# A selective scan moved to tiles of four states by 32 channels, with TensorE forming the input products

## The chip, the cores and the metric

The kernel runs on one core of a Trainium2 chip. The metric is the device time of one execution in microseconds; three runs of the kernel before gave 3259.67, 3264.71 and 3269.91, median 3264.71. One further execution was taken with the hardware profiler, and all rows below are from it. Engines are named as in the profile: PE is TensorE, DVE is VectorE, ACT is ScalarE, POOL is GpSimd, SP is SyncE, which here only issues DMAs.

## The reference, cut to what matters

The model is a small language-model tower over 2048 tokens of width 192: two Mamba layers ("tok", 16 states), one Mamba-like layer ("attn", 64 states) and a feed-forward part with attention and routing. The change touches the selective scan of the first three:

```
delta  = softplus(dt @ dt_proj_w + dt_proj_b)            # [t, d], d = 384 channels
deltaA = exp(delta[..., None] * A)                        # [t, d, n], n = 16 or 64 states
dBu    = delta[..., None] * Bm[:, :, None, :] * u[..., None]
h[t]   = deltaA[t] * h[t-1] + dBu[t]                      # the scan over time
y      = einsum('bldn,bln->bld', h, Cm) + u * D
out    = y * silu(res) @ out_proj_w
```

In the kernel B = 1 and all 2048 tokens form one sequence. Everything is float32.

## The kernel before, in words

The program is written by hand, one instruction stream per engine, ordered by semaphores. For each of the three layers (`k` = 0, 1, 2) there is a preparation, a scan stage and an out-projection.

Layout: channels lie on the 128 partitions, in `NJ` = 3 tiles of 128; time is cut in `NC` = 4 chunks of `CK` = 512. `u`, `delta`, `dtu` (delta*u) and `gate` are [128, 3, 2048] tiles in SBUF. PSUM is `bank`, eight banks of 512 float32 columns.

Preparation (lines 1028 to 1093 on PE, 746 to 800 on DVE, 514 to 578 on ACT): normalisation, in-projection, convolution, SiLU, the projection to B, C and dt rows (line 1067; for the third layer dt is a row of its own, line 1073), dt through its own projection (line 1083), softplus in several steps (lines 532, 537, 778 to 780) to `delta`. GpSimd forms `dtu` per chunk (line 425) as soon as a chunk of delta is there. The B and C rows are split in three bfloat16 parts (`split`, line 763) and stacked by DMA (line 358) on 96 partitions, so that a bfloat16 matmul with a selection matrix `sel` spreads one row over all partitions exactly enough.

Scan stage: for each chunk and each state (one step = one state, all 384 channels, 512 times), helper `steps` runs four steps a turn in hardware loops. In a step:

- PE spreads the B row (line 1119) and the C row (line 1123) over 128 partitions and adds the products of three steps earlier into banks 0 to 2 with identity matmuls (`add_up`, line 1106, `LAG` = 3).
- ACT copies both rows to SBUF (lines 590, 605), forms exp(A*delta) for three channel tiles into banks 5 to 7 (line 614) and copies the last column of h to `state` (`carry`, line 584).
- POOL multiplies dtu with B for channel tile 2 (`b_last`, line 434) and, when a step is scanned, h with the C row for all three tiles (line 450).
- DVE multiplies dtu with B for tiles 0 and 1 (`b_times`, line 817) and runs the three scans (line 825) in place in `h_slot`, a ring of four.

There are 4 x (16 + 16 + 64) = 384 steps. After a chunk DVE multiplies the sum with the gate (`take_y`, line 805); after the last, PE runs the out-projections (line 1138) and DVE adds them to the residual (line 850).

Of the kernel before, what the change touches and what calls it, by code (L numbers as in the profile page):

```python
# [13 lines left out]
F32 = mybir.dt.float32  # L14
# [20 lines left out]
STEP0 = (0, NC * TOK_N, 2 * NC * TOK_N, 2 * NC * TOK_N + NC * ATT_N)  # L35
NB = 3
A_LOG_MAX = 85.0
H_SLOTS, C_SLOTS, B_SLOTS = 4, 4, 4
VJ = 2
B_BANK, C_BANK, A_BANK = 3, 4, 5  # L40
OUT_BANKS = ((3, 4), (5, 6), (0, 1), (2, 7))
GATE_BANKS = (0, 0, 3, 0)
LAG = 3
# [25 lines left out]
def build(nc, x, emb, norm_w, w_in, conv_w, conv_b, x_proj, dt_w, dt_b, a_log, d_skip, w_out, ffn, consts, out):  # L69


    with ExitStack() as ctx:
# [13 lines left out]
        c_row = sb("c_row", [P, C_SLOTS, CK])  # L86
        weights = sb("weights", [P, 32 * P // 2 + 2 * 2 * DI])
        sel = weights[0:3 * 32, 0:32 * P // 2].bitcast(BF16).rearrange("p (m k) -> p m k", k=P)
# [7 lines left out]
        a_sb = [sb(f"a{k}", [P, NJ, BLOCK_N[k]]) for k in range(NB)]  # L96
        diag = sb("diag", [P, NJ, P])
        state = sb("state", [P, ATT_N, NJ])
# [39 lines left out]
        h_slot = scratch[:, 3 * L // 2:].rearrange("p (s j t) -> p s j t", s=H_SLOTS, j=NJ)  # L138
# [6 lines left out]
        b_row = scratch[:, 0:B_SLOTS * CK].rearrange("p (s t) -> p s t", s=B_SLOTS)  # L145
# [39 lines left out]
        o_sb = scratch[0:CH, 0:4 * L].rearrange("p (i t) -> p i t", i=4)[:, 0:2]  # L185
        qk_dram = nc.dram_tensor("qk_parts", (2, HEADS, KR, L), BF16, kind="Internal").ap()
# [37 lines left out]
        s_dt_in = sem("s_dt_in")  # L224
# [8 lines left out]
        s_b_bc = sem("s_b_bc")  # L233
        s_c_bc = sem("s_c_bc")
        s_bu = sem("s_bu")
        s_b_row = sem("s_b_row")
        s_bu_pool = sem("s_bu_pool")
        s_c_row = sem("s_c_row")
        s_a = [sem(f"s_a{j}") for j in range(NJ)]
        s_scan = [sem(f"s_scan{j}") for j in range(NJ)]  # L240
# [74 lines left out]

        block = ctx.enter_context(nc.Block())
# [3 lines left out]
        def _(sp):  # L320
# [12 lines left out]
            for k in range(NB):  # L333
# [4 lines left out]
                sp.dma_start(a_sb[k][:], a_log[k].rearrange("(j p) n -> p j n", p=P)).then_inc(s_small, 16)  # L338
# [10 lines left out]
            stacked = 0  # L349
            for k in range(NB):  # L350
                if k:
                    sp.wait_ge(s_gate_in, NC * k)
                sp.dma_start(w_in_sb[:], w_in[k].rearrange("(i p) n -> p i n", i=2)).then_inc(s_win, 16)

                sp.wait_ge(s_split, NC * (k + 1))
                for g in range(max(1, 2 * BLOCK_N[k] // 32)):
                    for part in range(3):
                        sp.dma_start(part_stack(stack, part, g, 0, L),
                                     parts[32 * g:32 * g + 32, part, :]).then_inc(s_stack, 16)

# [36 lines left out]
        SMALL_DMAS = 16 * (2 + NB * 5)  # L397
# [1021 lines left out]
```

## Time and profile before

| | us |
|---|---|
| median of three runs | 3264.71 |
| the profiled execution | 3261.38 |
| its span, first to last instruction | 3259.6 |
| VectorE busy | 2701.9 (83%) |
| TensorE matmul busy | 2515.1 (77%) |
| GpSimd busy | 1915.3 (59%) |
| ScalarE busy | 1821.3 (56%) |
| 1152 scans on VectorE | 1391.9 |
| 384 products with C on GpSimd | 1328.9 |

Busy shares are over the whole span, and the stages differ: the scan stages lie at 154.6 to 463.1, 605.1 to 913.8 and 1068.3 to 2267.5 us, the feed-forward part runs from there to the end, and GpSimd does next to nothing in it. A duration in the profile overlaps the next instruction on the same engine by some tenths of a microsecond, so the distance of two starts says what an instruction costs in a queue. The mean TensorE clock granted was 0.936 of full.

### The profile page before, as it was taken

To read this page: it belongs to the slowest core of one execution; us is meant where nothing else is said; L and a number is where in the kernel's file an instruction comes from. 1 tells how busy PE (TensorE), PEld (TensorE's weight loads), DVE (VectorE), ACT (ScalarE), POOL (GpSimd) and SP (SyncE) were. 2 spreads that over 40 slices of the span, in tenths; PEclk is the share of its full clock that TensorE was granted. 3 is DMA by queue.
4 is the path that set the end of the run, shared out by engine and by line. 5 is a ranking of instruction groups with operands and counts; after the bars stand their busy time and mean duration, and the time that the engine had idled before them with its cause. 6 is when DMAs were issued, how large, how long until landed. Compare 5 with 4: busy or idle time off the path is not lost.

```text
span 3259.6 us, 31976 instructions
## 1 busy us (share of the span) xinstructions
PE 2515.1 (77%) x7674; PEld 920.7 (28%) x7674; DVE 2701.9 (83%) x2874; ACT 1821.3 (56%) x3084; POOL 1915.3 (59%) x841
## 2 busy tenths in 40 slices
PE   5677778677789677777777777777865998999998
PEld 2222232222233222222222222222432222222233
DVE  4799976999957999999999999998565887888621
ACT  2665645666526666666666666665130665666640
POOL 2399970799922999999999999998140000000000
PEclk8799998899998899999999999999775999999999
DMA  2000000000000000000000000000104001000000
GB/s 46 12 0 0 1 0 0 12 0 0 1 0 20 0 0 0 0 0 0 0 0 0 0 0 0 0 0 0 37 31 144 6 10 25 10 10 1 1 0 20
DMA packets 21474, 31.76 MB, mean 10 GB/s; under 512 B 8076, under 2 KB 15247, under 8 KB 21392
## 3 DMA queue, kind: packets, MB, share of 16 engines
q1 hardware_dynamic: 18928, 22.93, 2.6%
q0 software_dynamic: 2464, 7.87, 1.1%
q8 instruction: 36, 0.59, 0.1%
q14 instruction: 46, 0.38, 0.0%
HBM read 17.27 MB, written 11.01 MB: 9 GB/s over the span
## 4 chain that ended last, share of the span: by engine, by line
POOL 40%; PE 28%; issue 19%; DVE 7%; ACT 2%; DMA 2%; SPq 1%; POOLq 1%; ACTq 0%; DVEq 0%
POOL scratch L450 32%; POOL scratch L434 7%; PE bank L1237 6%; PE bank L1266 5%; PE bank L1250 5%; PE bank L1356 2%; PE bank L1138 2%; PE bank L1307 1%; PE bank L1036 1%; DVE region L779 1%; PE bank L1067 1%; DVE region L760 1%; DMA stack<-c_row 1%; PE bank L1212 1%; PE bank L1003 1%
## 5 line engine op out<-in xcount | busy, mean ns | idle before, releaser
L825 DVE TENSOR_TENSOR_SCAN scratch<-bank,state,scratch 128x512 f32<-128x512 f32 x1152 | 1391.9, 1261 | 3.7 <-ACT bank L614 2.4
L450 POOL TENSOR_TENSOR scratch<-scratch,c_row 128x1536 f32<-128x1536 f32 x384 | 1328.9, 3461 | 56.4 <-ACT state L584 56.4
L1106 PE MATMUL bank<-scratch,ident 128*128 128x512 f32 x2304 | 1083.9, 607 | 32.7 <-DVE region L805 23.7
L614 ACT ACTIVATE bank<-region,a 128x512 f32<-128x512 f32 x1152 | 770.0, 692 | 130.1 <-DVE scratch L825 126.7
L915 DVE TENSOR_REDUCE max_part<-bank 128x1 f32<-128x512 f32 x768 | 478.1, 683 | 125.1 <-PE bank L1237 124.8
L1106 PEld LDWEIGHTS bank<-scratch,ident 128*128 128x128 f32 x2304 | 432.2, 194 | 452.9 <-issue 393.9
L590 ACT ACTIVATE scratch<-bank 128x512 f32<-128x512 f32 x384 | 229.3, 597 | 525.3 <-PE bank L1119 499.9
L1123 PE MATMUL bank<-stack,weights 96*128 96x512 bf16 x384 | 151.4, 394 | 456.0 <-ACT c_row L605 456.0
L669 ACT ACTIVATE scratch<-bank 128x1024 f32<-128x1024 f32 x384 | 372.7, 1021 | 227.0 <-PE bank L1266 226.1
L434 POOL TENSOR_TENSOR scratch<-region,scratch 128x512 f32<-128x512 f32 x384 | 494.4, 1288 | 0.0
L817 DVE TENSOR_TENSOR scratch<-region,bank 128x1024 f32<-128x1024 f32 x384 | 458.4, 1194 | 14.0 <-ACT scratch L590 14.0
L313 POOL DMA_DIRECT2D stack<-qk_parts x8 | 5.5, 684 | 413.0 <-ACT scratch L669 413.0
L605 ACT ACTIVATE c_row<-bank 128x512 f32<-128x512 f32 x384 | 227.0, 591 | 0.0
L1237 PE MATMUL bank<-region,stack 96*128 96x512 bf16 x512 | 192.7, 425 | 37.7 <-DMA stack<-qk_parts 33.3
L1123 PEld LDWEIGHTS bank<-stack,weights 96*128 (+1 forms) x384 | 36.8, 96 | 652.1 <-ACT c_row L605 524.5
L1250 PE MATMUL bank<-scratch,region 128*32 128x512 f32 x1536 | 203.8, 607 | 0.4 <-ACT scratch L669 0.4
L1119 PE MATMUL bank<-stack,weights 96*128 96x512 bf16 x384 | 149.8, 390 | 61.1 <-DVE scratch L817 40.5
L422 POOL TENSOR_TENSOR region<-region,scratch 128x1536 f32<-128x1536 f32 x6 | 20.5, 3432 | 251.8 <-ACT scratch L532 251.8
L1266 PE MATMUL bank<-stack,region 99*128 (+1 forms) x512 | 158.0, 395 | 12.0 <-DMA stack<-c_row 11.2
L1036 PE MATMUL bank<-region,weights 96*128 96x512 f32 x288 | 140.1, 648 | 1.1 <-ACT region L543 1.1
L1119 PEld LDWEIGHTS bank<-stack,weights 96*128 (+1 forms) x384 | 37.4, 97 | 256.3 <-issue 195.7
L425 POOL TENSOR_TENSOR region<-region 128x1536 f32<-128x1536 f32 x12 | 48.2, 4019 | 95.4 <-DVE region L780 95.4
(196 smaller groups left out, 1965.7 us busy)
## 6 DMA issues: line engine op xcount, KB each, us to landing
qk_parts<-scratch SPq DMA_DIRECT2D x12, 384.0 KB
qk_parts<-region SPq DMA_DIRECT2D x12, 384.0 KB
stack<-qk_parts POOLq DMA_DIRECT2D x8, 384.0 KB, 3.7
stack<-scratch SPq DMA_DIRECT2D x18, 128.0 KB, 2.4
region<-qk_parts SPq DMA_DIRECT2D x1, 1536.0 KB, 9.4
stack<-qk_parts SPq DMA_DIRECT2D x4, 384.0 KB, 11.9
scratch<-qk_parts POOLq DMA_DIRECT2D x1, 1536.0 KB, 9.6
region<-qk_parts POOLq DMA_DIRECT2D x1, 1536.0 KB, 10.4
```

What stands on the lines that cost most here:

```text
L434: pool.tensor_tensor(h_slot[:, v % H_SLOTS, VJ:NJ], dtu[:, VJ:NJ, ck(c)], b_row[:, v % B_SLOTS].unsqueeze(1).broadcast_to([P, NJ - VJ, CK] ...
L450: pool.tensor_tensor(h_slot[:, i], h_slot[:, i], cr, ALU.mult).then_inc(s_hc, 1)
L590: act.activation(b_row[:, v % B_SLOTS], bn(B_BANK), ACT.Copy).then_inc(s_b_row, 1)
L614: act.activation(bn(A_BANK + j), delta[:, j, ck(c)], ACT.Exp, scale=a_sb[k][:, j, bass.ds(s + i, 1)]).then_inc(s_a[j], 1)
L669: act.activation(p_slot[:, 2 * (kt % 2) + half], bank[:, 2 * half:2 * half + 2, :], ACT.Exp).then_inc(f_p, 1)
L817: dve.tensor_tensor(h_slot[:, v % H_SLOTS, 0:VJ], dtu[:, 0:VJ, ck(c)], bn(B_BANK).unsqueeze(1).broadcast_to([P, VJ, CK]), ALU.mult).then_i ...
L825: dve.tensor_tensor_scan(h_slot[:, i, j, :], bn(A_BANK + j), h_slot[:, i, j, :], state[:, bass.ds(s + i, 1), j:j + 1].rearrange("p a b -> ...
L915: dve.tensor_reduce(max_part[:, m // 4, m % 4:m % 4 + 1], bank[:, 5 + m % MAX_RING, :], AX_X, ALU.max).then_inc(f_mred, 1)
L1106: ins = pe.matmul(bn(j), ident[:], h_slot[:, v % H_SLOTS, j, :], start=first, stop=last, skip_group_check=True)
L1237: pe.matmul(bank[:, 5 + m % MAX_RING, :], q_stack[0:KR, q_cols(c, head, P, qt * P)], k_stack[g % 2][0:KR, head, r * CK:(r + 1) * CK], star ...
L1250: ins = pe.matmul(bank[32 * h:32 * h + 32, 4, :], v_sb[:, kt, HG * g + h, :], p_slot[:, 2 * (kt % 2) + h // 2, h % 2, :], start=kt == 0, s ...
L1266: ins = pe.matmul(bank[:, h, :], k_stack[g % 2][0:KR + 3, h, kt * P:(kt + 1) * P], q_stack[0:KR + 3, q_cols(c, h, CK)], start=True, stop=True)
```

## The change

The scan works on tiles of 4 states x 32 channels. A channel block `j` of 128 channels and four states (`q`) are a quad: four scans (`i` = 0 to 3), each of 128 partitions = 4 states x 32 channels, 512 times. There are 3 x 4 x (4 + 4 + 16) = 288 quads, all written out without hardware loops.

- delta is written to DRAM by SyncE when it is ready, and read back per chunk and channel block so that each group of 32 partitions holds the same 32 channels (`rep`, in the place of delta). ACT's exponential then reads it with a scale per partition and writes to a ring `a_ring` in SBUF, one buffer per `i`.
- dtu is transposed in place by PE and DVE (48 transposes and 12 copies a layer), B comes out of the projection already transposed (`b_turned`: time on the partitions), and ACT makes 128 x 128 diagonals of it (`diag_part`, 16 a quad of states, shared by the three channel blocks). PE multiplies them (`grow`): weights are 128 times x 32 channels of dtu, the moving operand is a diagonal, and the output of each of the four states goes to its own 32 partitions (`tile_position`), so banks 4 to 7 receive delta*u*B.
- the C row is spread by one matmul per four states (`sel` repeats each row over 32 partitions).
- the states are summed by PE with the 128 x 32 matrix `fold`, four products for the four `i`, each into its own 32 partitions of bank `j`.
- DVE only scans, reading the decay from SBUF and the input from PSUM, and multiplies with the gate per channel block. POOL only multiplies h with C, 2048 elements a quad. `H_SLOTS` is 3, `LAG` is 2.

The core of the diff:

```diff
+                for c in range(NC):
+                    sp.wait_ge(s_delta, NC * k + c + 1)
+                    sp.dma_start(rows[:, :, ck(c)], delta[:, :, ck(c)]).then_inc(s_delta_out, 16)
+                sp.wait_ge(s_dtu, NC * (k + 1))
+                sp.wait_ge(s_delta_out, 16 * NC * (k + 1))
+                for c in range(NC):
+                    for j in range(NJ):
+                        if c:
+                            sp.wait_ge(s_a[NN - 1], quad(k, c - 1, BLOCK_Q[k] - 1, j) + 1)
+                        for nn in range(NN):
+                            sp.dma_start(rep[j][ND * nn:ND * nn + ND],
+                                         delta_dram[j * P:(j + 1) * P, ck(c)].rearrange("(i p) t -> p i t", p=ND)).then_inc(s_rep[j], 16)
...
-                            pool.tensor_tensor(h_slot[:, i], h_slot[:, i], cr, ALU.mult).then_inc(s_hc, 1)
+                for x in range(QUAD0[k], QUAD0[k + 1]):
+                    pool.wait_ge(s_c_row, x // NJ + 1)
+                    pool.wait_ge(s_carry, x + 1)
+                    cr = c_row[:, x // NJ % 2, :].unsqueeze(1).broadcast_to([P, NN, CK])
+                    pool.tensor_tensor(h_slot[:, x % H_SLOTS], h_slot[:, x % H_SLOTS], cr, ALU.mult).then_inc(s_hc, 1)
...
+                def diag_part(gq, item):
+                    c, q, _ = place(k, NJ * gq)
+                    nn, b = item // TB, item % TB
+                    act.activation(b_diag(gq, nn)[:, b * P:(b + 1) * P], ident[:], ACT.Copy,
+                                   scale=b_turned[:, TB * c + b, NN * q + nn:NN * q + nn + 1]).then_inc(s_b_diag, 1)
+                def decay(x, i):
+                    ...
+                        act.wait_ge(s_scan[i], x)
+                    act.activation(a_ring[:, i, :], rep[j][:, i, :], ACT.Exp, scale=a_sb[k][:, NN * j + i, q:q + 1]).then_inc(s_a[i], 1)
+                def carry(x):
+                    act.wait_ge(s_scan[NN - 1], x + 1)
+                    act.activation(state[:, q, NN * j:NN * j + NN], h_slot[:, x % H_SLOTS, :, CK - 1], ACT.Copy).then_inc(s_carry, 1)
...
+                def scan(x, i):
+                    dve.wait_ge(s_a[i], x + 1)
+                    dve.wait_ge(s_b[i], x + 1)
+                    dve.tensor_tensor_scan(h_slot[:, x % H_SLOTS, i, :], a_ring[:, i, :], bn(B_BANK + i), state[:, q, g:g + 1],
+                                           ALU.mult, ALU.add).then_inc(s_scan[i], 1)
...
+                def grow(x, i):
+                    ...
+                        pe.wait_ge(s_scan[i], x)
+                    for b in range(TB):
+                        at = c * CK + b * P + ND * i
+                        for nn in range(NN):
+                            ins = pe.matmul(bank[ND * nn:ND * nn + ND, B_BANK + i, b * P:(b + 1) * P], dtu[:, j, at:at + ND],
+                                            b_diag(x // NJ, nn)[:, b * P:(b + 1) * P], start=True, stop=True,
+                                            tile_position=(0, ND * nn), skip_group_check=True)
+                    ins.then_inc(s_b[i], 1)
+                def add_up(x):
+                    pe.wait_ge(s_hc, x + 1)
+                    ...
+                    for i in range(NN):
+                        ins = pe.matmul(bank[ND * i:ND * i + ND, j, :], fold[:], h_slot[:, x % H_SLOTS, i, :], start=q == 0,
+                                        stop=q == BLOCK_Q[k] - 1, tile_position=(0, ND * i), skip_group_check=True)
+                    ins.then_inc(s_ysum, 1)
+                for x in range(first, end):
+                    if x - LAG >= first:
+                        add_up(x - LAG)
+                    if x % NJ == 0 and x + NJ < end:
+                        row_c(x // NJ + 1)
+                    if x + 1 < end:
+                        for i in range(NN):
+                            grow(x + 1, i)
...
+                    for b in range(TB * c, TB * c + TB):
                         for j in range(NJ):
-                            ins = pe.matmul(bn(3, 1), w_x_sb[k][:, j, G:G + 1], u[:, j, ck(c)], start=j == 0, stop=j == NJ - 1)
+                            ins = pe.matmul(bank[:, 3, b % 8 * n:b % 8 * n + n], u[:, j, b * P:(b + 1) * P], w_x_sb[k][:, j, 0:n],
+                                            start=j == 0, stop=j == NJ - 1)
```

## Rows read from the trace of the kernel before

**Rows 1.** Busy time by stretch: each engine's us (instructions), then granted TensorE clock.

```profile
154.60:463.10 308.50, 218.22 (x521) 85.03 (x521) 303.33 (x258) 191.15 (x382) 291.22 (x128) 0.96 0.00 0
1068.30:2267.50 1199.20, 870.38 (x2057) 327.20 (x2057) 1196.88 (x1026) 793.83 (x1533) 1177.74 (x512) 0.99 0.00 0
```

**Rows 2.** Groups: count, busy us, mean ns, idle before; scans of the third stage, line 896.

```profile
L825 DVE TENSOR_TENSOR_SCAN scratch<-bank,state,scratch 128x512 f32<-128x512 f32 x768 | 927.7, 1261 | 1.2 <-ACT bank L614 0.8 <-POOL scratch L434 0.4
...
L896 DVE TENSOR_TENSOR_SCAN scratch<-scratch 128x2048 f32<-128x2048 f32 x1 | 4.4, 4424 | 0.0
```

**Rows 3.** Timeline of a state step: start us, us until the last of xN ends.

```profile
1203.78 0.21 ACT L584 ACTIVATE state<-scratch 128x3 f32 x1
1203.88 0.69 ACT L614 ACTIVATE bank<-region,a 128x512 f32<-128x512 f32 x1
1205.07 3.50 POOL L450 TENSOR_TENSOR scratch<-scratch,c_row 128x1536 f32<-128x1536 f32 x1
1205.69 1.20 DVE L817 TENSOR_TENSOR scratch<-region,bank 128x1024 f32<-128x1024 f32 x1
1206.81 3.63 DVE L825 TENSOR_TENSOR_SCAN scratch<-bank,state,scratch 128x512 f32<-128x512 f32 x3
1208.46 1.34 POOL L434 TENSOR_TENSOR scratch<-region,scratch 128x512 f32<-128x512 f32 x1
1209.68 3.52 POOL L450 TENSOR_TENSOR scratch<-scratch,c_row 128x1536 f32<-128x1536 f32 x1
1210.35 1.20 DVE L817 TENSOR_TENSOR scratch<-region,bank 128x1024 f32<-128x1024 f32 x1
```

**Rows 4.** TensorE: timeline, and a stretch of 0.03 us with its count.

```profile
1204.17 2.74 PE L1106 MATMUL bank<-scratch,ident 128*128 128x512 f32 x6
2601.19 1.07 PE L1250 MATMUL bank<-scratch,region 128*32 128x512 f32 x8
493.73:493.76 0.03, 0.03 (x4) 1.00 0.00 0
```

**Rows 5.** Shorter products: timeline, and the stretch with its clock (0.50).

```profile
2479.82 1.49 PE L1221 MATMUL bank<-weights,region 96*128 96x192 f32 x4
2479.00:2482.00 3.00, 3.00 (x9) 1.73 (x8) 2.38 (x5) 0.33 (x1) 0.00 (x0) 0.50 0.39 154
```

**Rows 6.** ScalarE: timeline of two exponentials, and two groups of other sizes.

```profile
604.32 1.30 ACT L614 ACTIVATE bank<-region,a 128x512 f32<-128x512 f32 x2
L532 ACT ACTIVATE scratch<-scratch 128x1536 f32<-128x1536 f32 x12 | 17.1, 1471 | 0.0
L510 ACT ACTIVATE scratch<-scratch 128x512 f32<-128x512 f32 x5 | 3.1, 629 | 36.0 <-DVE scratch L732 36.0
```

**Rows 7.** Start of the second scan stage: timeline, and the clock around it.

```profile
600.47 1.76 DVE L780 TENSOR_TENSOR region<-region 128x1536 f32<-128x1536 f32 x1
605.11 2.46 DVE L825 TENSOR_TENSOR_SCAN scratch<-bank,state,scratch 128x512 f32<-128x512 f32 x2 [0.80 <-ACT bank L614]
594.70:618.00 23.30, 5.87 (x9) 1.85 (x10) 21.58 (x17) 12.16 (x21) 17.04 (x7) 0.50 0.00 0
```

**Rows 8.** DMA issues with KB and us to landing; SyncE's issue of three.

```profile
stack<-scratch SPq DMA_DIRECT2D x18, 128.0 KB, 2.4
region<-qk_parts SPq DMA_DIRECT2D x1, 1536.0 KB, 9.4
571.39 1.80 SPq L358 DMA_DIRECT2D stack<-scratch  x3
```

**Rows 9.** Very short products: ns min/median/max, first and last start.

```profile
L1164 PE MATMUL bank<-w_router_sb,region x64: 252/354/377, 2331.4 to 2347.9; 96*128 96x4 f32 x64
```

**Rows 10.** End of the first scan stage: timeline.

```profile
461.76 1.28 DVE L825 TENSOR_TENSOR_SCAN scratch<-bank,state,scratch 128x512 f32<-128x512 f32 x1 [0.40 <-POOL scratch L434]
475.63 15.61 PE L1138 MATMUL bank<-region,w_out_sb 128*96 128x512 f32 x36
491.28 1.22 DVE L850 TENSOR_TENSOR resid<-resid,bank 96x1024 f32<-96x1024 f32 x1 [3.93 <-PE bank L1138]
```

More of the change, by code:

```diff
@@ L95, in build @@
         vec_sb = sb("vec_sb", [P, 3, NB, NJ])
[L96 removed]
+        a_sb = [sb(f"a{k}", [P, NT, BLOCK_Q[k]]) for k in range(NB)]
         diag = sb("diag", [P, NJ, P])
[L98 removed]
+        state = sb("state", [P, ATT_N // NN, NT])
         ident = sb("ident", [P, P])
@@ new lines, in carry @@
+                def carry(x):
+                    _, q, j = place(k, x)
+                    act.wait_ge(s_scan[NN - 1], x + 1)
+                    act.activation(state[:, q, NN * j:NN * j + NN], h_slot[:, x % H_SLOTS, :, CK - 1], ACT.Copy).then_inc(s_carry, 1)
+                for item in range(NN * TB):
+                    diag_part(first // NJ, item)
+                for i in range(NN):
+                    decay(first, i)
+                copy_c(first // NJ)
+                for item in range(2 * NN):
+                    diag_part(first // NJ + 1, item)
@@ L846, in _, with take_y @@
-                take_y(NC - 1)
+                for item in range(NJ * NC):
+                    c, j = item // NJ, item % NJ
+                    dve.wait_ge(s_turn, NJ * NC * k + item + 1)
+                    dve.tensor_copy(dtu[:, j, ck(c)], bn(6 + item % 2)).then_inc(s_dtu_turned, 1)
+                def take_y(x):
+                    c, _, j = place(k, x)
+                    dve.wait_ge(s_ysum, x + 1)
+                    dve.tensor_tensor(gate[:, j, ck(c)], bn(j), gate[:, j, ck(c)], ALU.mult).then_inc(s_y, 1)
@@ new lines, in scan @@
+                def scan(x, i):
+                    _, q, j = place(k, x)
+                    g = NN * j + i
+                    dve.wait_ge(s_a[i], x + 1)
+                    dve.wait_ge(s_b[i], x + 1)
+                    dve.tensor_tensor_scan(h_slot[:, x % H_SLOTS, i, :], a_ring[:, i, :], bn(B_BANK + i), state[:, q, g:g + 1],
+                                           ALU.mult, ALU.add).then_inc(s_scan[i], 1)
+                first, end = QUAD0[k], QUAD0[k + 1]
+                for x in range(first, end):
+                    if x - H_SLOTS >= first and place(k, x - H_SLOTS)[1] == BLOCK_Q[k] - 1:
+                        take_y(x - H_SLOTS)
+                    if x >= H_SLOTS:
+                        dve.wait_ge(s_ysum, x - H_SLOTS + 1)
+                    for i in range(NN):
+                        scan(x, i)
@@ L847, in _ @@
+                for x in range(end - H_SLOTS, end):
+                    take_y(x)
                 for c in range(NC):
@@ new lines, in _ @@
+                for item in range(NJ * NC):
+                    c, j = item // NJ, item % NJ
+                    if j == 0:
+                        pe.wait_ge(s_dtu, NC * k + c + 1)
+                    if item >= 2:
+                        pe.wait_ge(s_dtu_turned, NJ * NC * k + item - 1)
+                    for b in range(TB):
+                        ins = pe.transpose(bank[:, 6 + item % 2, b * P:(b + 1) * P], dtu[:, j, c * CK + b * P:c * CK + (b + 1) * P], ident[:])
+                    ins.then_inc(s_turn, 1)
```

311 lines of the change are left out of this document (128 added, 183 removed).

## The prediction

> **What bounds the kernel now.** I read the busy time by stage first [rows 1]. The three scan stages take 308.5, 308.7 (the same stage of the second layer, a row like the first) and 1199.2 us, 1816.4 of the span of 3259.6. In them VectorE is busy 98 to 99.8% and GpSimd 94 to 98%, TensorE 73%, ScalarE 66%. The rest (the feed-forward part behind 2267.5 us, the stretches between the scans) the change touches only at its edges. Then the costliest group of the largest scan stage [rows 2]: 768 scans are 927.7 of its 1199.2 us. Last the order in time inside one state step [rows 3]. A step lasts 4.66 us, from the product at 1205.69 to the next at 1210.35, and VectorE has no gap in it: 1.12 us for the product with B (1205.69 to 1206.81) and 3.54 us for three scans, 1.18 us each. GpSimd has hardly a gap either: 3.39 us for the product with C (1205.07 to 1208.46) and 1.22 us for its share of the product with B (1208.46 to 1209.68), 4.61 in all. So VectorE sets the step and GpSimd stands 0.05 us behind it. A stage average would not tell which; the step does. The block averages 1199.2/256 = 4.68 us a step, so four engines handing work around added only 0.5% to the bound.
>
> **The new scan step.** The unit is now a quad: four scans of 128 x 512, each of 4 states x 32 channels. There are 3 x 4 x (4+4+16) = 288 quads, so 1152 scans as before.
>
> VectorE: the product with B goes. A quad is 4 scans, 4 x 1.18 = 4.72 us. The scan now reads its decay from SBUF and its input from PSUM, where it was the other way round; it keeps one large operand in each memory, so I keep 1.18. The bounds: 1.1, the pace of one long scan read from SBUF alone (4.4 us for 2048 elements, line 896 [rows 2], a quarter of it is 1.1), and 1.26, the whole duration of one scan with no overlap [rows 2], so 4.4 to 5.0 us a quad. 9 of 12 products with the gate in a block fall between scans; priced at 0.6 us each they add 27 x 0.6 = 16 us over the blocks.
>
> GpSimd: the share with B goes and the product with C grows from 1536 to 2048 elements. Two sizes give its slope: (3.39 - 1.22)/1024 = 2.12 ns an element, so 3.39 + 512 x 2.12 = 4.48 us. It starts when ScalarE has copied the last column, and it still ends 0.24 us before VectorE wants the next.
>
> TensorE gets the new work. A quad has 64 products of 128 x 32 weights with 128 columns. An f32 product is two instructions, as the 6 for 3 identity products show [rows 4]: 6 in 2.74 us, the last 0.59, so 0.43 us for 512 columns a pass. What decides is whether four products in four column groups run together. The trace has that form in other stages: eight instructions of 128 x 32 weights in 1.07 us, and four that start within 0.03 us of each other, where one after the other would need 8 x 0.43 = 3.4 us [rows 4]. So one pass of four costs what one costs. At 128 columns a pass is a quarter, 0.107 us, if the time follows the columns; the 192-column products do, four in 1.49 us with the last 0.53, 0.32 us each at the half clock of that window [rows 5], which is 0.107 for 128 columns at full clock. A quad: 4 blocks x 4 scans x 2 passes x 0.107 = 3.42; the state sum, 4 products of 512 columns in four groups, 2 x 0.43 = 0.86; the C row 0.39/3 = 0.13; together 4.41 us. That is 94% of 4.72, the least certain part. It holds only if the 32-column weight loads hide behind 0.107 us of columns; in the rows they hide behind 0.43 us. An exposed load is about 0.03 us: the eight of [rows 4] take 1.07 where 0.43 + 0.59 and 0.02 of staggered starts are 1.04. With 34 passes a quad, every load exposed makes it 5.4 us.
>
> ScalarE: four exponentials at 0.61 (two in 1.30, the last 0.69 [rows 6]) = 2.44; the copy of the last columns takes 0.10 of its queue (1203.78 to 1203.88); a 128 x 128 diagonal block, from the exponential less 384 elements at 0.82 ns (1471 ns for 1536 elements less 629 for 512, over 1024 [rows 6]), 0.29. A quad with eight diagonal blocks is 4.86, one with none but the C copy 3.0, mean 4.25. Two of three quads exceed 4.72 by 0.14; each exponential may come three scans late before VectorE waits, so this is covered. The copies of B and C rows (0.60 and 0.59 a step) go or are thinned out.
>
> So scans cost 288 x 4.72 + 16 = 1375 us against 1816: -441.
>
> **Around the scans.** Start of a block: today 2.9 us pass from the last delta (row of line 780, ends 602.23) to the first scan at 605.11 [rows 7]. Now SyncE writes the last quarter of delta to DRAM (768 KB), then waits for all of it and reads the first replicated tile (4 DMAs, 1 MB). Landing times of 2.4 us for 128 KB and 9.4 for 1536 KB [rows 8] give 2.4 us plus 5 us per MB: 5.6 + 6.9 = 12.5, plus the first exponential 0.7: 13.2, and 0.8 for tiles two and three, which arrive 5.1 us apart against 4.72. That is +11.1 us a block, +33. GpSimd's product for dtu (3.43 us), the 48 transposes, VectorE's copies and 16 diagonal blocks lie beside it. In that gap TensorE idles, and the clock stood at 0.50 around the first scans even before [rows 7]; a quad at half clock costs it 8.8 us, so I add 4 us a block, +12. At the change of chunk a tile of delta is read again: its last reader ends two quads before the next one needs it, 9.9 us, against 6.9 plus about 1.8 of issue (three issues took 1.80 us [rows 8]); hidden, 1 MB a quad against the 5 us it takes. SyncE has nothing else queued there but the next in-projection weights.
>
> B transposed: 24 small instructions per chunk between the projection and the delta matmul, priced between 0 (beside ScalarE) and 24 x 0.26 = 6.2 us, from 64 such small ones in 16.5 us [rows 9]. ScalarE has 0.6 + 1.9 us of other work then. In the token layers I take 7 us of at most 25 a block, +14; in the third block they replace the one-row matmuls of line 1073 of about the same length, 0.
>
> End of a block: today 463.04 (last scan) to 492.50, 29.5 us [rows 10], most of it the 48 out-projection instructions with two state sums in front and between. Now the first out-projection (5.1) covers GpSimd's last product, then two state sums (1.7), three out-projections (15.4) and the residual (1.2), 23.9 with waits: -5.5 a block, -16.5. Start of the program: nine more small DMAs, +2.
>
> **Sum** against the profiled execution's 3261.4 (span 3259.6 and 1.8 around it; the median of the runs is 3264.7, 0.1% more): 3261.4 - 441 + 33 + 12 + 14 - 16.5 + 2 = 2865; against the median 2868. I say 2870.
>
> **Rivals.** Each tenth of a us per quad is 29 us.
> 1. TensorE becomes the bound by its loads, 5.3 to 5.4 us a quad. For: 32 loads a scan where one step had 8, and only 6% slack. Against: the loads of four groups start together and long passes hide them. 2870 + 288 x 0.6 = 3045.
> 2. Hand-over: ScalarE's late last-column copy delays GpSimd, or waits add up, 5.0 to 5.1 a quad. For: VectorE, GpSimd, ScalarE and TensorE are all at 90% or more. Against: the present step holds its bound with 1% slack on GpSimd. 2870 + 288 x 0.3 = 2956.
> 3. Slower than before: TensorE cannot issue the small products fast enough. There are 64 x 2 + 8 = 136 matmuls and as many loads a quad. Break-even is at 4.72 + (3261 - 2865)/288 = 6.1 us, 45 ns a pair; if the column groups didn't overlap at 128 columns it would be 128 x 0.107 = 13.7. For: the trace has no long run of such pairs; the eight in 1.07 us, the last 0.59, are 68 ns apart on average, the densest I found. Against: four start within 0.03 us [rows 4]. Priced at twice the break-even share, 8.4 us a quad: 2870 + 288 x 3.7 = 3935.
> 4. The change's DMAs don't hide: tiles of delta late by 5 us at each of 9 chunk changes, 2915.
>
> The Trainium skill, "TensorE: Matmul & The Clock Gate", Part 1 ("Wait — 56ns, not 53.3ns?"), says that with hardware decode off the sequencer spends about 62 ns on each MATMUL; by that rule a quad would take 136 x 0.062 = 8.4 us, rival 3. The trace speaks against it with the four starts in 0.03 us, though a queue filled ahead could hide it. The Trainium skill, "Runtime: NRT & Kernel Launch", section "Instruction fetch mechanics", has instructions fetched in blocks of 256 and hidden behind the issue; no run here shows a fetch once per quad, which the unrolled TensorE stream needs.
>
> **Chances.** Forecast 0.52; rival 1 0.21; rival 2 0.12; rival 3 0.11; rival 4 0.04. The forecast's own range is 2790 (scans at 4.45) to 2930 (all start and B terms at their upper ends). With rivals 1, 2 and 4 the range is 2790 to 3110, which leaves out rival 3 and the tails. Faster by over 0.3% (about 10 us, what a measurement can tell) 0.88, within 0.01, slower 0.11.
>
> **What would show it.** Right: scans 1.18 us apart through a block, VectorE's busy share over 97% in it, four products of 128 columns starting together and groups 0.107 us apart, TensorE at full clock, about 13 us from the last delta to the first scan, GpSimd's product 4.5 us. Rival 1: VectorE's idle before a scan ends with a TensorE product, TensorE without gaps. Rival 2: it ends with ScalarE's exponential or with the state sum. Rival 3: groups over 0.19 us apart. The forecast is wrong if a quad takes 4.9 us or more, or if a scan itself is longer with its operands swapped.

## The result and the profile after

The changed kernel takes 2889.23 us (median of 4 runs, 2886.98 to 2893.98); the kernel before took 3267.31 us beside it. The ratio is 0.884, 95% interval [0.8807, 0.8874]. The forecast was 2870 us, the range 2790 to 3110. The step that carries the gain came as forecast; one cost that the forecast had at nothing did not, and the time lies 19 us above it. The profiled execution took 2886.98 us, its span is 2885.2, which is 374.4 less than before.

By stretch, the answer to [rows 1] with all stretches shown; columns: us, then busy us (instructions) of PE, PEld, DVE, ACT and POOL, granted clock, DMA share, GB/s.

```profile
0.00:167.00 167.00, 125.67 (x413) 59.88 (x417) 97.23 (x136) 73.24 (x108) 38.49 (x26) 0.81 0.26 55
167.00:414.10 247.10, 232.55 (x6503) 184.06 (x6491) 233.00 (x202) 207.35 (x494) 214.41 (x47) 0.98 0.23 51
414.10:569.90 155.80, 143.53 (x485) 62.07 (x489) 94.11 (x116) 72.50 (x108) 27.62 (x8) 0.82 0.11 33
569.90:813.40 243.50, 229.65 (x6459) 179.52 (x6451) 232.41 (x202) 207.10 (x494) 214.31 (x47) 0.99 0.24 52
813.40:969.90 156.50, 139.33 (x468) 62.53 (x471) 98.88 (x120) 72.95 (x108) 27.70 (x8) 0.89 0.12 35
969.90:1893.30 923.40, 903.34 (x26127) 714.79 (x26117) 907.44 (x778) 839.66 (x2031) 874.00 (x191) 0.99 0.07 16
1893.30:2885.20 991.90, 861.88 (x3850) 295.23 (x3850) 630.07 (x1009) 442.30 (x519) 59.27 (x37) 0.89 0.08 24
```

The three scan stages (second, fourth and sixth line) take 1414.0 us instead of 1816.4, 402.4 less. The stretches ahead of them grew by 12.4, 13.8 and 2.0 us (before they were 154.6, 142.0 and 154.5), and the last stayed (992.1 before). The sum is -374.4, so everything the change did is in these lines.

The costliest groups, which answer to [rows 2] and [rows 3]; columns: line, engine, operation, tiles, count | busy us, mean ns | idle before, and what ended it.

```profile
L468 POOL TENSOR_TENSOR scratch<-scratch,c_row 128x2048 f32<-128x2048 f32 x288 | 1316.9, 4594 | 137.7 <-ACT state L626 136.6
L851 DVE TENSOR_TENSOR_SCAN scratch<-stack,state,bank 128x512 f32<-128x512 f32 x1152 | 1355.8, 1257 | 38.0 <-PE bank L1144 29.3
L1144 PE MATMUL bank<-scratch,region 128*32 128x128 f32 x27648 | 1096.3, 274 | 38.1 <-issue 32.9
L620 ACT ACTIVATE stack<-region,a 128x512 f32<-128x512 f32 x1152 | 819.8, 715 | 97.1 <-DVE scratch L851 79.8
```

The reads of the replicated delta in the list of DMA issues (KB each, median us to landing), beside [rows 8]:

```profile
region<-delta_rows SPq DMA_DIRECT2D x144, 256.0 KB, 6.3
```

A scan takes 1257 ns where it took 1261: swapping which operand lies in PSUM changed nothing. Where the lost time went is in the two idle columns: TensorE stood 32.9 us for "issue", that is with nothing in the trace that it waited for, and 29.3 us of VectorE's idle ended with TensorE's products.

Now the middle of a chunk, the answer to [rows 3]: VectorE's timeline from 1095 us; columns: start, us until the last of xN ends.

```profile
1094.32 18.82 DVE L851 TENSOR_TENSOR_SCAN scratch<-stack,state,bank 128x512 f32<-128x512 f32 x16
```

GpSimd's product with C and TensorE's state sum, from the timeline of all engines at 1100 us:

```profile
1096.14 9.19 POOL L468 TENSOR_TENSOR scratch<-scratch,c_row 128x2048 f32<-128x2048 f32 x2
...
1101.21 1.04 PE L1158 MATMUL bank<-scratch,fold 128*32 128x512 f32 x8
```

Sixteen scans run without a gap. By the starts of the scans, all quads away from the changes of chunk and the starts take 4.687 us, 1.17 a scan, against 4.72 forecast. Two products with C take 9.19 us, 4.6 each, and the sum 1.04 until its last ends.

Then a change of chunk, the one at 217 us, in VectorE's timeline, with the idle time before an instruction and its releaser in brackets:

```profile
212.61 12.97 DVE L851 TENSOR_TENSOR_SCAN scratch<-stack,state,bank 128x512 f32<-128x512 f32 x11
226.92 1.28 DVE L851 TENSOR_TENSOR_SCAN scratch<-stack,state,bank 128x512 f32<-128x512 f32 x1 [1.34 <-PE bank L1144]
228.63 1.28 DVE L851 TENSOR_TENSOR_SCAN scratch<-stack,state,bank 128x512 f32<-128x512 f32 x1 [0.43 <-PE bank L1144]
230.31 1.28 DVE L851 TENSOR_TENSOR_SCAN scratch<-stack,state,bank 128x512 f32<-128x512 f32 x1 [0.40 <-PE bank L1144]
232.31 0.69 DVE L843 TENSOR_TENSOR region<-bank,region 128x512 f32<-128x512 f32 x1 [0.73 <-PE bank L1158]
```

SyncE's timeline there, the twelve reads of the next chunk:

```profile
216.03 11.24 SPq L401 DMA_DIRECT2D region<-delta_rows  x12
```

And TensorE's matmuls around the gap:

```profile
222.54 0.38 PE L1144 MATMUL bank<-scratch,region 128*32 128x128 f32 x3
225.71 0.30 PE L1144 MATMUL bank<-scratch,region 128*32 128x128 f32 x1 [2.79 <-issue]
```

No scan waits here for an exponential, that is for a tile of delta: the reads hide, as forecast. But TensorE stops for 2.79 us in the middle of a run of products, and the scans then wait for it. The same place by stretch (columns as in the first fence; the last line is a quiet stretch in the middle of a chunk):

```profile
222.80:225.70 2.90, 0.12 (x3) 0.00 (x0) 2.79 (x3) 2.00 (x6) 2.90 (x2) 1.00 0.92 207
225.70:226.60 0.90, 0.89 (x32) 0.89 (x36) 0.00 (x0) 0.71 (x2) 0.90 (x1) 1.00 1.02 228
226.60:230.00 3.40, 3.40 (x69) 3.12 (x61) 2.56 (x2) 0.00 (x0) 2.91 (x1) 0.50 1.04 221
1100.00:1120.00 20.00, 19.82 (x587) 15.64 (x582) 20.00 (x18) 19.11 (x49) 19.36 (x6) 1.00 0.01 4
```

During the stop the DMA engines are 92% busy at 207 GB/s; 0.9 us after TensorE resumed the granted clock halves for 3.4 us, as after five of the nine changes, and passes of four products start 0.21 us apart instead of 0.109. In the quiet stretch of the last line the DMA share is 0.01.

TensorE's program is written out, and its instructions arrive by DMA too, in packets of 16 KB (queue q8 of the profile: 336 packets beside TensorE's 88,548 matmuls and weight loads). From the packets' own times: in the quiet stretch one comes every 4 to 5 us; in this burst they start at 214.08, 222.94 and 229.41, 8.9 and 6.5 us apart. TensorE stops at 222.92 and resumes at 225.71, 1.6 us after the packet that started at 222.94 had landed (1.19 us long). This holds at every stop of the scan stages that is longer than 1 us and that the profile puts down to no engine: in all 17 of them TensorE resumes 1.2 to 1.7 us after a packet of that queue has landed, though these packets come only every 4.5 us in the median. The packets themselves hardly get longer (1.28 us in the median beside dense reads, 1.02 in quiet stretches); what moves is when they start. The distance of the first scans of successive quads shows what that costs: over 4.687 a quad, the nine changes cost 6.5, 3.7, 6.1, 3.7, 7.7, 5.0, 7.9, 6.0 and 5.9 us, 52 in all (48 in a second profile of the same kernel); the products with the gate explain 1.82 of each. The first quads of the three stages cost 5.8, 2.0 and 3.7 us over.

### The profile page after: what moved, and what is told of

The parts are those of the page before. It is cut to its first block, busy times and chain, and to the rows that moved or that the text cites. A ratio compares the mean times of both kernels' runs of the same rounds, so it can differ in the third digit from the quotient of the medians.

```text
span 2885.2 us, 100124 instructions
## 1 busy us (share of the span) xinstructions
PE 2635.9 (91%) x44274; PEld 1558.1 (54%) x44274; DVE 2293.1 (79%) x2559; ACT 1915.1 (66%) x3858; POOL 1455.8 (50%) x361
## 4 chain that ended last, share of the span: by engine, by line
PE 55%; issue 19%; DVE 19%; DMA 3%; ACT 2%; SPq 1%; POOL 1%; DVEq 0%; ACTq 0%; POOLq 0%
PE bank L1144 16%; DVE scratch L851 12%; PE bank L1275 6%; PE bank L1304 5%; PE bank L1288 5%; PE bank L1158 4%; PE bank L1053 2%; PE bank L1177 2%; PE bank L1394 2%; PE bank L1345 1%; PE bank L1084 1%; PE bank L1156 1%; DVE region L811 1%; DMA stack<-c_row 1%; PE bank L1102 1%
## 5 line engine op out<-in xcount | busy, mean ns | idle before, releaser
L468 POOL TENSOR_TENSOR scratch<-scratch,c_row 128x2048 f32<-128x2048 f32 x288 | 1316.9, 4594 | 137.7 <-ACT state L626 136.6
L851 DVE TENSOR_TENSOR_SCAN scratch<-stack,state,bank 128x512 f32<-128x512 f32 x1152 | 1355.8, 1257 | 38.0 <-PE bank L1144 29.3
L1144 PE MATMUL bank<-scratch,region 128*32 128x128 f32 x27648 | 1096.3, 274 | 38.1 <-issue 32.9
L1144 PEld LDWEIGHTS bank<-scratch,region 128*32 128x32 f32 x27648 | 999.7, 110 | 210.2 <-issue 149.0
L620 ACT ACTIVATE stack<-region,a 128x512 f32<-128x512 f32 x1152 | 819.8, 715 | 97.1 <-DVE scratch L851 79.8
L1144 PE MATMUL bank<-c_row,region 128*32 128x128 f32 x9216 | 547.7, 274 | 1.7 <-issue 1.7
L1144 PEld LDWEIGHTS bank<-c_row,region 128*32 128x32 f32 x9216 | 496.0, 110 | 5.0 <-issue 4.9
L602 ACT ACTIVATE scratch<-ident,weights 128x128 f32<-128x128 f32 x1152 | 390.1, 389 | 34.8 <-DVE region L812 17.9
L1158 PE MATMUL bank<-scratch,fold 128*32 128x512 f32 x2304 | 303.6, 596 | 2.5 <-issue 2.5
L602 ACT ACTIVATE c_row<-ident,weights 128x128 f32<-128x128 f32 x384 | 130.8, 389 | 0.0
```

Of the source, the lines that this page charges most:

```text
L468: pool.tensor_tensor(h_slot[:, x % H_SLOTS], h_slot[:, x % H_SLOTS], cr, ALU.mult).then_inc(s_hc, 1)
L602: act.activation(b_diag(gq, nn)[:, b * P:(b + 1) * P], ident[:], ACT.Copy, scale=b_turned[:, TB * c + b, NN * q + nn:NN * q + nn + 1]).the ...
L620: act.activation(a_ring[:, i, :], rep[j][:, i, :], ACT.Exp, scale=a_sb[k][:, NN * j + i, q:q + 1]).then_inc(s_a[i], 1)
L851: dve.tensor_tensor_scan(h_slot[:, x % H_SLOTS, i, :], a_ring[:, i, :], bn(B_BANK + i), state[:, q, g:g + 1], ALU.mult, ALU.add).then_inc( ...
L1144: ins = pe.matmul(bank[ND * nn:ND * nn + ND, B_BANK + i, b * P:(b + 1) * P], dtu[:, j, at:at + ND], b_diag(x // NJ, nn)[:, b * P:(b + 1) * ...
L1158: ins = pe.matmul(bank[ND * i:ND * i + ND, j, :], fold[:], h_slot[:, x % H_SLOTS, i, :], start=q == 0, stop=q == BLOCK_Q[k] - 1, tile_posi ...
```

## Experiments

**1. No tile read again.** The reads and waits of chunks 1 to 3 go.

```
-                        for nn in range(NN):
+                        for nn in range(NN if c == 0 else 0):
-                    if i == 0 and q == 0:
+                    if i == 0 and q == 0 and c == 0:
```

> The tiles of delta are read from DRAM for the first chunk only; chunks 1 to 3 compute their decay from the first chunk's delta (wrong values, same instructions). In the changed kernel a quad takes 4.687 us in the middle of a chunk, and each of the nine chunk changes costs 5.8 us beyond that, of which the three products with the gate explain 1.75 (quads of 5.27). Fetch theory: the other 4 us come from the tile reads, because blocks of TensorE's instructions queue behind them: 9 x 4 = 36 us go, 2889 -> 2853, TensorE has no idle over 0.6 us at a change. Late-tile theory (ScalarE waits for the tile): the same 2853. Own-work theory (the diagonal skip product and the gate make TensorE late there, the reads do nothing): 2889 +- 5.

Measured: 2852.68 us (2850.4 to 2857.84), ratio 0.8721 [0.8695, 0.8746], against 2889.23 for the changed kernel. All nine changes now cost 1.81 to 1.83 us. The products' group:

```profile
L1141 PE MATMUL bank<-scratch,region 128*32 128x128 f32 x27648 | 1092.5, 275 | 17.8 <-issue 12.7
```

TensorE's stop of 32.9 us is down to 12.7, what is left lies at the starts, where the reads remained. So the reads cost 36 us, though no scan waits for one.

**2. The same traffic where nobody wants it.** On top of experiment 1, in the third layer, twelve bursts of twelve DMAs from `delta_rows` to a spare DRAM tensor, in the middle of chunks. They touch no SBUF and no tile, and no computing engine waits for them (only SyncE does, at the end of the last burst of a chunk).

```
+                        for q in (4, 8, 12):
+                            for j in range(NJ):
+                                sp.wait_ge(s_a[NN - 1], quad(k, c, q, j) + 1)
+                                for nn in range(NN):
+                                    sp.dma_start(spare_dram[q // 4 - 1, nn, ...], delta_dram[...]).then_inc(s_spare, 16)
```

> As e1_no_reread, and in the third layer the same DMAs (12 of 256 KB, 2 KB rows) run in the middle of each chunk, at the 5th, 9th and 13th group of states, from DRAM to an unused place in DRAM: 12 bursts that nothing in the scan waits for, at places with no other change of work. Fetch theory: each burst stops TensorE's stream for 1.5 to 3 us and costs 2 to 4 us, so 24 to 48 us over e1_no_reread: about 2877 to 2901, and the instruction packets come over 6 us apart in the bursts. Late-tile theory: no cost, equal to e1_no_reread. Own-work theory: no cost, 2889.

Measured: 2912.74 us (2906.4 to 2916.04), ratio 0.8892 [0.8865, 0.892], 60 us over experiment 1: 5 us a burst, more than expected. The stops moved to the middle of the chunks, the first burst's by stretch:

```profile
1016.00:1030.00 14.00, 9.95 (x269) 9.17 (x265) 10.39 (x10) 9.76 (x23) 12.41 (x3) 0.88 0.83 175
```

TensorE is busy 9.95 of 14 us there. The products' group:

```profile
L1152 PE MATMUL bank<-scratch,region 128*32 128x128 f32 x27648 | 1090.0, 275 | 42.2 <-issue 40.7
```

TensorE stood still from 1021.59 to 1025.45, and its instruction packets started at 1014.80, 1022.47 and 1030.05. The theory that the burst delays TensorE's instructions stands; a late tile, a port of SBUF or the hand-over at the change are out as causes of these stops, since none of them is there. That it is the packets and not something else in TensorE's issue rests on their times alone, but on many: in this run too TensorE resumes from all 26 such stops 1.1 to 1.6 us after a packet has landed. Whether the packets wait for the DMA engines or for DRAM no run separates; these bursts write to DRAM as much as they read.

**3. The state sum twice.** Eight more instructions a quad for TensorE; y comes out doubled.

```
+                    for turn in range(2):
                         for i in range(NN):
```

> The four products that sum the states are done twice per quad (y is doubled), which adds 2 passes of 512 columns, 0.86 us of TensorE a quad and nothing elsewhere. If TensorE's price of a quad is the 4.41 us that was worked out, it becomes the bound at 5.27 and the middle quads go from 4.687 to 5.27: + 288 x 0.58 = 167 us, 3056. If 32-column weight loads were exposed TensorE would already be at 5.3 and it would go to 6.1 (it is not, since quads take 4.687). If TensorE were well below, under 3.8, nothing would change: 2889.

Measured: 3077.0 us (3068.77 to 3084.55), ratio 0.9392 [0.9364, 0.9421].

```profile
1100.00:1150.00 50.00, 50.00 (x1335) 37.04 (x1331) 44.88 (x38) 42.22 (x102) 43.03 (x10) 1.00 0.01 4
```

TensorE has become the bound, and quads take 5.21, 5.21 and 5.67 us, mean 5.36 (5.27 expected): the C row comes in every third. Less the 0.86 of the second sum (a sum in the chain of experiment 4), TensorE's price for the changed quad is 4.50 us. The extra work costs 5.36 - 4.69 = 0.67 us a quad, all but the 0.2 us that TensorE had been idle.

**4. Shorter scans.** The scans cover 384 of 512 columns (the rest of h is zero), so VectorE's price falls to about 3.7 us a quad.

```
-                    dve.tensor_tensor_scan(h_slot[:, x % H_SLOTS, i, :], ...
+                    dve.tensor_tensor_scan(h_slot[:, x % H_SLOTS, i, 0:384], ...
```

> Each scan covers 384 of its 512 columns (the rest of h is zero), a quarter less work for VectorE and nothing else. VectorE falls to 4 x (1.171 - 0.267) = 3.6 us a quad. If VectorE is the bound, the quad falls to the next one: GpSimd's product with C, 4.48 us, TensorE's 4.41 just below: 288 x (4.687 - 4.5) = 54 us less, 2835. If the 4.687 is set by a hand-over of several engines and not by the four scans: 2889 +- 5. If nothing else stood near, it would go to 4.25 (ScalarE's mean): 2763.

Measured: 2871.71 us (2869.15 to 2884.66), ratio 0.877 [0.8746, 0.8794]; 2835 were expected. The chain of waits from 1100 us (start, us, what):

```profile
1100.60 0.32 PE bank L1133
1100.92 3.63 PE bank L1146 x128
1104.56 0.86 PE bank L1160 x8
1105.41 3.49 PE bank L1146 x128
```

The same stretch by engine:

```profile
1100.00:1150.00 50.00, 50.00 (x1504) 41.08 (x1500) 40.73 (x44) 47.13 (x117) 50.00 (x12) 1.00 0.02 4
```

VectorE was the bound: with shorter scans a quad falls to 4.55 us. No lower, because of GpSimd: its products follow each other without a gap, 4.55 us apart. The chain names TensorE, but TensorE's own beat is 4.35, 4.35 and 4.95 us, and the long quad holds, beside the C row, a wait for GpSimd's product. GpSimd's timeline from 1100 us and the weight load of TensorE's state sum:

```profile
1099.35 54.76 POOL L468 TENSOR_TENSOR scratch<-scratch,c_row 128x2048 f32<-128x2048 f32 x12
1113.19 0.16 PEld L1160 LDWEIGHTS bank<-scratch,fold 128*32 128x32 f32 x8 [0.20 <-POOL scratch L468]
```

Without that wait TensorE would need about the 4.50 us of experiment 3. The changes of chunk cost more, about 9.5 us each over 4.55 a quad against 5.8 in the changed kernel, 33 us in all, and that is most of the miss. TensorE, which the bursts stop, has only 0.05 us of slack a quad here, where it had 0.19; that this is the reason is an argument and no run tests it.

**5, 6. Fewer reads in flight.** At the changes of chunk each read waits until the third (or second) before it has landed; twelve separate semaphores. The changed kernel was run once more beside the second of them.

```
+                                m = NN * j + nn - 3
+                                if m >= 0:
+                                    sp.wait_ge(s_rep[m], 16 * (NC * k + c + 1))
```

> The changed kernel, but at chunk changes SyncE issues a tile DMA only when the third before it has landed, so at most 768 KB are in flight and the DMA rings are shorter. Fetch theory with a queue (an instruction block waits behind what is queued): TensorE's stops of 1.5 to 2.9 us shrink, but the tiles come later (12 DMAs at about 3 per 5.5 us take 22 us where tile three is needed after 19), so ScalarE waits 1 to 3 us instead: 2889 - 9 x 1.5 = 2875, between 2860 and 2895. If the fetch suffers from the load itself and not from the queue's length: as after, or up to 30 us slower by late tiles.

> As with three tile reads in flight, with two. Theory (a dense burst of tile reads delays TensorE's instruction packets, so a thinner one delays them less): with three in flight a read landed in 4.7 us and a change cost 2.6 us, 1.8 of them the gate products; with two, some 130 KB/us and 24 us for the twelve reads, the excess falls to 1.8 to 2.4 us at a change: 2858 to 2864 us against 2864.5 with three. Rival (the tiles come late once they are read this slowly, as they did in the slices at 98 KB/us): the first scan of a change waits for its exponential and that one for a read, 5 us and more at each of nine changes, 2890 us and above.

> The changed kernel once more, beside the next two on the same chip, so that they are compared with it and not only with the kernel before: 2889 us (2885 to 2895). Its quads behind the nine changes of chunk cost 3.7 to 8.0 us in excess of 4.69 each, 5.8 us on average, as in its first profile.

Measured: three in flight 2864.53 us (2854.07 to 2865.6), ratio 0.8755 [0.8741, 0.8769]; two 2877.17 (2871.67 to 2879.92), 0.8792 [0.8777, 0.8808]; the changed kernel once more 2888.6 (2877.2 to 2895.85), 0.8833 [0.8816, 0.885]. The run with three in flight was taken on another chip than the other two, so the ratios to the kernel before are what compares them. With three, the burst runs at 176 GB/s (218 to 232 us) instead of 201 (217 to 232) and the changes cost 3.7, 2.3, 2.8, 2.6, 1.8, 2.5, 2.5, 2.0 and 2.6 us, 23 in all; a read lands in 4.7 us instead of 6.3, and TensorE's issue stops shrink from 32.9 to 16.1 us. With two, TensorE has no gap through the burst, and at none of the nine changes a stop of over 0.5 us that the profile puts down to no engine:

```profile
218.00:236.00 18.00, 18.00 (x489) 13.62 (x485) 18.00 (x17) 14.09 (x35) 16.62 (x4) 1.00 0.53 139
```

But the rival came true, at a smaller price than it gave (the changes cost 4.5 us each, 40 in all): at each change the third quad waits for its tile, as ScalarE's timeline shows (2.93 us before its exponentials end with a read):

```profile
242.17 1.95 ACT L625 ACTIVATE stack<-region,a 128x512 f32<-128x512 f32 x3 [2.93 <-DMA region<-delta_rows]
```

**7. Three in flight at the starts too.** The test of the chunk number goes, so the first twelve reads of a layer are paced as well.

```
-                            if c:
-                                m = NN * j + nn - 3
+                            m = NN * j + nn - 3
```

> Three reads in flight at the three starts of the scans too, where all twelve are issued at once in the kernel with three in flight. Theory: the first exponential waits for the first four reads, the fourth of which now is issued only when the first has landed; they have the queues to themselves, though, so the first scan starts within 1 us of where it did, and TensorE's stop behind it (5.8, 2.0 and 3.7 us in excess over the first quads) shrinks to under 2 us each: 2857 to 2862 us. Rival: what the start wants is the first tile soon, and the wait for the first read costs 2 us or more at each start while the stop stays: 2868 us or more.

Measured: 2856.74 us (2852.16 to 2862.36), ratio 0.8731 [0.8717, 0.8746], 32 us below the changed kernel beside it and the fastest version that computes all. The start of the second stage, first in the changed kernel:

```profile
563.00:590.00 27.00, 20.74 (x570) 16.75 (x571) 22.40 (x22) 20.66 (x50) 11.64 (x3) 1.00 0.63 136
```

and with the paced starts, where the first scan came at 560.39 and TensorE gets through 750 matmuls instead of 570:

```profile
563.00:590.00 27.00, 24.61 (x750) 20.14 (x753) 25.81 (x22) 26.14 (x66) 21.20 (x5) 1.00 0.26 60
```

The two stretches don't start at the same work, so they show the traffic, not a gain. By the scans' starts the first quads cost 3.3, 1.5 and 1.5 us over 4.687, against 4.4, 1.4 and 2.1 with the starts unpaced (experiment 5). That is 1.6 us of gain; the two intervals overlap, and whether pacing the starts helps at all stays open.

**8 to 10. Tiles in slices.** One DMA fills all 128 partitions of one 32-channel slice, its source repeated four times, so that the first scan of a quad could start after 256 KB instead of 1 MB. Once with all in flight, once with three, once with two.

```
-                            sp.dma_start(rep[j][ND * nn:ND * nn + ND],
-                                         delta_dram[j * P:(j + 1) * P, ck(c)].rearrange("(i p) t -> p i t", p=ND))
+                            sp.dma_start(rep[j][:, i, :], delta_dram[at:at + ND, ck(c)].unsqueeze(0).broadcast_to([NN, ND, CK]))
```

> The tile of a channel block is read in four slices by the exponential's index i (128 partitions x 512, the four copies by a stride of 0 in the source) instead of four partition groups; slice i is read as soon as exponential i of the last group is done, and awaited only by exponential i. Same bytes, same count, but the reads begin up to 3.5 us earlier and spread over 14 us and more, never four at once. Fetch theory: stops of TensorE shrink in part, 2889 - 9 x 2 = 2871 (2855 to 2885). Start of a block: the first exponential needs one slice of 256 KB and not four, so the first scan comes about 3.8 us earlier, 3 x 3 = 9 us less on top: 2862. If the pace of the reads (218 KB/us) is all that counts: 2880.

> As e6_slices, and at chunk changes at most three slices in flight. Each slice may take 13 us until its exponential needs it, so the 22 us that 12 paced slices take against 28 us from the first release to the last need cost no lateness. Fetch theory: the stops nearly vanish, 9 x 3.5 = 31 us and the 9 us at the starts: 2849. Load theory: equal to e6_slices.

> As e7_slices_three with two in flight, about 512 KB per 4.2 us, 25 us for 12: still within 28 us. Fetch theory: as e7_slices_three or 2 us better, 2847, unless slices come late, then up to 10 us worse.

Measured: 2940.37 (2936.45 to 2945.25), 2944.34 (2936.32 to 2947.51) and 2940.99 us (2937.12 to 2943.95), ratios 0.9004 [0.8991, 0.9016], 0.9003 [0.8991, 0.9016] and 0.900 [0.8988, 0.9012]: 51 to 55 us slower than the changed kernel instead of 18 to 42 faster. All three expectations fail, and alike. The first one's burst by stretch:

```profile
222.00:242.00 20.00, 20.00 (x526) 14.53 (x522) 20.00 (x19) 18.39 (x47) 19.90 (x5) 1.00 0.27 98
```

Its exponentials' group:

```profile
L619 ACT ACTIVATE stack<-region,a 128x512 f32<-128x512 f32 x1152 | 819.8, 716 | 182.1 <-DMA region<-delta_rows 142.4
```

The reads move 98 GB/s at a DMA share of 0.27, where the other form moved 201 at 0.92. The share is about 4 of 16 engines (0.25), and a 2 KB packet takes 0.084 us, so four engines would move 98 KB/us: it fits. Pacing changes nothing, because the form itself holds the rate down. The exponentials wait 142.4 us for reads; the first three quads of the first stage take 9.6, 9.8 and 10.2 us, the third quad of a change 8.0 to 9.1. TensorE has no gap in this burst: at 98 GB/s the instructions mostly come in time. Not always: at two of the nine changes it stops for 0.9 and 1.5 us with nothing in the trace that it waited for, the longer one at 1476.7 us, in a stretch at 94 GB/s. The Trainium skill, "DMA: Bandwidth & Descriptors", "Rules for kernel authors", says that a source whose outermost dimension is a zero-stride broadcast of c copies is confined to at most c engines; here c is 4, and the share of 0.27 agrees. No run tried a source with another outermost dimension.

## Why the prediction was right, step by step

| step | predicted | measured | from |
|---|---|---|---|
| quads, 288 of | 1359 (4.72) | 1350 (4.687) | starts of the scans |
| products with the gate | 16 | 16 (9 x 1.82) | experiment 1 |
| TensorE's stops at nine changes | 0 | 36 | 52.4 less 16.4; experiment 1 gives 36.5 |
| first quads of three stages | 12 | 11.5 | starts of the scans |
| scan stages | 1387 | 1414 | the stretches |
| last delta to first scan | +33 | +28.0 | timelines |
| B transposed, prologue, ends | -0.5 | 0.0 | the rest of the stretches |

The difference of the spans, -374.4, is 1414.0 - 1816.4 + 28.0 + 0.0. Forecast were 1387 - 1816 + 33 - 0.5 = -396.5. So the 36 us of the stops were in part covered by luck: the quads came 9 us and the starts 5 us below their terms.

**The bound and its price: right.** The step that carries the gain, GpSimd and TensorE within 7% of VectorE and VectorE the slowest, holds. VectorE's price is 4.69 for 4.72; TensorE's 4.50 for 4.41, GpSimd's 4.55 for 4.48, both underestimated. The slack behind VectorE is 3% (GpSimd) and 4% (TensorE), not 5 and 7%. Of the signs named, VectorE's busy share of over 97% came in the third stage only (98.3%; 94.3 and 95.4% in the shorter two, where starts and changes weigh more). I had taken TensorE's passes at 0.107 us from 192-column products [rows 5]; they come at 0.109, and 32 of them take 3.49 us in experiment 4. What two instructions per product at 32 x 128 would do without cover was the least certain part, and rivals 1 and 3 hung on it: 128 matmuls and as many loads take 3.49 us, 27 ns a pair, with no load showing. The Trainium skill, "TensorE: Matmul & The Clock Gate", "Wait — 56ns, not 53.3ns?", gives 62 ns for a MATMUL with hardware decode off; this stream, at 27 ns a pair, does not go by that rule.

Three sums of the prediction are off, without weight for its forecast: rival 3's 8.4 us a quad is not twice the break-even share over 4.72 (that would be 7.5) but 2.7 times it, rival 1's sum gives 3043 and not 3045, and ScalarE's quad with the C copy alone adds up to 3.1 and not 3.0 us.

**Rival 2 (hand-over): wrong.** Sixteen scans without a gap; quads away from the edges hold 4.687 to 0.01 us.

**The change of chunk: the step that failed.** The prediction wrote "hidden" after comparing 9.9 us of room with 6.9 + 1.8 us of reading, and rival 4 doubted only whether the tile is in time. It is: in the whole third stage VectorE's idle before a scan ends with an exponential for 2.1 us, all of it at the start. So the term that failed is the cost of the reads at the change, put at nothing as "hidden": it measured 36 us, in TensorE's stops. What was not asked is what else has to come by DMA while the reads run at 200 GB/s. TensorE's written-out stream wants a packet of 16 KB every 4 to 5 us, and the prediction had the sentence on it but left it without a price. Here the Trainium skill, "Runtime: NRT & Kernel Launch", "Instruction fetch mechanics", says that crossing a block boundary is mostly hidden: it is, in the quiet middle of a chunk, and it isn't under the bursts, where a change costs 4.0 us more. The instruction queue's row of the changed kernel (packets, MB, share of 16 engines) says how much more depends on it; before it had 36 packets, 0.59 MB:

```profile
q8 instruction: 336, 5.51, 0.8%
```

**Start of a stage: right in kind, a little too dear.** VectorE's timeline at the second stage:

```profile
555.69 1.76 DVE L812 TENSOR_TENSOR region<-region 128x1536 f32<-128x1536 f32 x1
...
569.95 4.79 DVE L851 TENSOR_TENSOR_SCAN scratch<-stack,state,bank 128x512 f32<-128x512 f32 x4 [3.04 <-ACT stack L620]
```

SyncE's issues of the first reads:

```profile
561.02 10.13 SPq L401 DMA_DIRECT2D region<-delta_rows  x12
```

From the last delta (557.45) to the first scan 12.5 us against 2.9 before [rows 7], and 12.0 and 12.1 at the other two: +9.2, +9.6 and +9.3 where 11.1 stood, tiles two and three included. The write landed within 3.6 us (read issued at 561.02), not 5.6. **Half clock at the starts: wrong cause, right size.** The granted clock rose to 1.00 at 161.8, 561.1 and 963.9 us, while TensorE made the 48 transposes and before each first scan; it fell to half only later, for 3.4 us each, around the end of stops of 4.5 and 3.5 us in the first and the third stage. The 11.5 us in the first quads are in the main stops under the burst of reads again (how much of them is waiting for tiles two and three is not separated), so that they come near the 12 forecast is luck.

**B transposed and the ends: the sum right, its parts not.** After taking out starts and ends, the stretch ahead of the second stage grew by 7.3 us, as forecast (7). Ahead of the first it grew by 3.2 (9 forecast, prologue included), ahead of the third it shrank by 4.1 (0 forecast). The end of a stage takes 26.4 us, where 23.9 was forecast and 29.5 were before [rows 10]. TensorE's timeline there, its scan products left out:

```profile
414.34 5.36 PE L1177 MATMUL bank<-region,w_out_sb 128*96 128x512 f32 x12 [1.76 <-DVE scratch L851]
419.54 1.02 PE L1156 MATMUL bank<-region,diag 128*128 128x512 f32 x2
```

The diagonal products of line 1156 (about 1 us for each channel block) were not in the forecast's list: 2 of the 2.5 us.

## What to carry to other kernels

A transfer that arrives in time can still cost: when a program's instructions are written out and an engine runs through 16 KB of them every few us, a dense burst of reads delays these instructions, and pacing it so that it just arrives in time (three reads in flight here) gives back two thirds of the loss, while pacing it too hard turns it into late tiles. Ask of each burst both whether it lands before its reader and what else must pass meanwhile. A replicating DMA is to be judged by the form of its source, not by its bytes: the same bytes in the other order of dimensions came at half the rate.

## What the runs showed of the hardware

- TensorE takes 128 matmuls of 128 x 32 float32 weights with 128 columns, and their 128 loads, in 3.49 us: four column groups side by side, a pass every 0.109 us at full clock (2.4 GHz) and 0.213 at half (1.2 GHz).
- Under reads at about 200 GB/s, instruction packets came up to 8.9 us apart and TensorE stopped for 1.3 to 2.8 us at a time at the changes and up to 4.5 us at a start. At 139 GB/s it had no such stop at any change; at 94 to 98 GB/s, in the slices, two in nine changes, the longer of 1.5 us. With 176 GB/s at three in flight the changes cost 0.7 us more than the gate products, on average.
- Copies within DRAM alone, twelve bursts of 3 MB, cost 5 us each, and no computing engine waited for them.
- A DMA that repeats its source four times in its outermost dimension moved 98 GB/s; four DMAs of the same bytes, each to 32 partitions, 201 GB/s.
- The granted clock fell to half 0.9 us after the end of a stop of 2.8 us and stayed there for 3.4 us.
